# Mixed convolution kernels as rounded products over 72 rows, low parts on the vector engine, setup and anchor order changed

## The edit

- The mixing of kernels: `kernels` is loaded three times, into rows 0-7, 32-39 and 64-71 of a zeroed 72-row tile, and `att` is laid out three times before its turn. Rounded copies are made: rows 0-7 hold att hi and kernels hi, rows 32-39 att lo and kernels hi, rows 64-71 att hi and kernels lo. So one float32r matmul over 72 rows replaces each float32 matmul over 8 rows.
- The low parts of `worg` and `lora_dn` are made by VectorE, those of `kernels` by GpSimd, those of `lora_up` by GpSimd as before.
- The two layers of the mapping (`hidden`), the gelus, the attention's products and the tables are issued at other places.
- `anchors(i)` waits for `sl_sb` alone, and comes one phase later; the wait for `z2_sb` is at `conv2`, the next `slices` and `merge_w3`.

```diff
+            sp.wait_ge(s["kern_zero"], 1)
+            for k in range(3):
+                sp.dma_start(kernels[32 * k:32 * k + K1, :, :], t_in["kernels"]).then_inc(s["kernels_in"], 16)
...  ACT
-            gelu(0)
-            gelu(1)
             act.wait_ge(s["org_in"], 16)
             for c in range(4):
                 raw_hi(0, raw_org, c)
+            for r in range(R):
+                first_y_hi(r, 0)
+            gelu(0)
+            gelu(1)
+            for r in range(R):
+                first_y_hi(r, 1)
...
+            act.wait_ge(s["kernels_in"], 48)
+            for j in range(2):
+                for h in range(2):
+                    copy(kern_r[:, j, h * D:(h + 1) * D], kernels[:, j, h * D:(h + 1) * D], ACT.Copy).then_inc(s["kern_hi"], 1)
             act.wait_ge(s["dn_in"], 16)
             for c in range(4):
                 raw_hi(1, raw_dn, c)
...
+            copy(attR[:, :, :], pb[1][0:KS, 0:2 * B].rearrange("p (j b) -> p j b", j=2), ACT.Copy).then_inc(s["att_hi"], 1)
...  POOL
+            nc.gpsimd.memset(kernels[:, :, :], 0.0).then_inc(s["kern_zero"], 1)
+            for j in range(2):
+                for h in range(2):
+                    pool.wait_ge(s["kern_hi"], 2 * j + h + 1)
+                    part = slice(h * D, (h + 1) * D)
+                    lo(kern_r[64:KS, j, part], kernels[64:KS, j, part], kern_r[64:KS, j, part]).then_inc(s["kern_lo"], 1)
             for c in range(4):
-                pool.wait_ge(s["raw_hi"], c + 1)
-                lo(worg[1][:, c], raw_org[:, c, :], worg[0][:, c]).then_inc(s["org_lo"], 1)
-            for c in range(4):
-                raw_lo(1, raw_dn, c)
-            for c in range(4):
-                raw_lo(2, raw_up, c)
+                up_lo(c)
...  DVE
+            def org_lo(c):
+                dve.wait_ge(s["raw_hi"], c + 1)
+                tt(worg[1][:, c], raw_org[:, c, :], worg[0][:, c].bitcast(F32), ALU.subtract).then_inc(s["org_lo"], 1)
+            def dn_lo(c):
+                dve.wait_ge(s["raw_hi"], 4 + c + 1)
+                tt(lora_dn[1][:, c], raw_dn[:, c, :], lora_dn[0][:, c].bitcast(F32), ALU.subtract).then_inc(s["dn_lo"], 1)
             for half in range(2):
...
+                if half == 0:
+                    org_lo(0)
                 for r in range(R):
                     first_y_lo(r, half)
+                    if half == 0 and r < R - 1:
+                        org_lo(r + 1)
-            for r in range(R):
-                sum_rows(r)
             dve.wait_ge(s["att_ps"], 1)
...  reduce_max of the attention
+            for r in range(R):
+                sum_rows(r)
...  reciprocal; att three times
+            for c in range(4):
+                dn_lo(c)
             dve.wait_ge(s["kq1_hi"], 1)
...  KQ1's low part
+            dve.wait_ge(s["attT_sb"], 1)
+            dve.wait_ge(s["att_hi"], 1)
+            tt(attR[32:32 + K1, :, :], attT[32:32 + K1, :, :], attR[32:32 + K1, :, :].bitcast(F32), ALU.subtract).then_inc(s["att_lo"], 1)
             softmax0(0)
...  PE
-            hidden(0)
...
             first_conv(0)
-            pe.wait_ge(s["hid_sb"], 2)
-            hidden(1)
+            hidden(0)
...
                 first_from_y(0, r)
-            tables(0)
+                if r == 1:
+                    pe.wait_ge(s["hid_sb"], 2)
+                    hidden(1)
             for r in range(R):
                 first_from_y(1, r)
...  attention's products
+            pe.wait_ge(s["setup2_in"], 32)
+            pe.wait_ge(s["y_f"], 1)
+            tables(0)
             tables(1)
...
             def mix_kernels(j):
                 for h in range(2):
-                    mm(pb[agg_bank(j, h)][0:B, :], attT[:, j, :], kernels[:, j, h * D:(h + 1) * D], start=True, stop=True)\
+                    mm(pb[agg_bank(j, h)][0:B, :], attR[:, j, :], kern_r[:, j, h * D:(h + 1) * D], start=True, stop=True)\
                         .then_inc(s["agg_ps"], 1)
             pe.wait_ge(s["y_f"], CG)
+            pe.wait_ge(s["kern_lo"], 4)
+            pe.wait_ge(s["att_lo"], 1)
             mix_kernels(0)
             first_from_y(2, 3)
-            pe.wait_ge(s["raw_lo"], 4)
+            pe.wait_ge(s["dn_lo"], 4)
...
             def slices(i):
+                if i:
+                    pe.wait_ge(s["z2_sb"], i)
...
             def anchors(i):
                 pe.wait_ge(s["sl_sb"], i + 1)
-                pe.wait_ge(s["z2_sb"], i + 1)
...
             def conv2(i):
+                pe.wait_ge(s["z2_sb"], i)
...
             slices(0)
-            apply_w2(0, 0, phases=range(2))
+            apply_w2(0, 0, phases=range(3))
             anchors(0)
-            apply_w2(0, 0, phases=range(2, 3))
+            apply_w2(0, 0, phases=range(3, 4))
             conv2(1)
-            apply_w2(0, 0, phases=range(3, 4))
```

More of the change, by code:

```diff
@@ L112, in build @@
         raw_dn = over_wb("raw_dn", [P, 4, D], 0)
-        kernels = over_wb("kernels", [K1, 2, S * S], 8 * KB)
+        KS = 64 + K1
+        kernels = over_wb("kernels", [KS, 2, S * S], 8 * KB)
         agg_out = over_wb("agg_out", [B, 2, S * S], 16 * KB)
@@ L155, in build, with over_y1 @@
         ctx_w = over("ctx_w", [P, 2, CG, R * CO], 2 * 4 * G * P * R, YB_at[0], 4 * 4 * G * P * R)
+        def over_y1(name, shape, at, dt=F32):
+            return over(name, shape, 2 * 4 * G * P * R + at, YB_at[0], 4 * 4 * G * P * R, dt)
+        kern_r = over_y1("kern_r", [KS, 2, S * S], 8 * KB, F32R)
+        att = over_y1("att", [B, 2, 96], 4 * KB)
+        attR = over_y1("att_r3", [KS, 2, B], 5 * KB, F32R)
         fside = sb("fside", [P, CG])
@@ L175, in build @@
         att_r = sb("att_r", [B, 2])
-        att = sb("att", [B, 2, K1])
-        attT = sb("attT", [K1, 2, B])
+        attT = sb("attT", [KS, 2, B])
         ysum = sb("ysum", [P, R, GB])
@@ L202, in build @@
             tables_ps kq0_sb kq1_hi kq1_lo delta_slice_sb slice_w_hi slice_w_lo bias3_added gelu_table
-            hid_ps hid_sb att_ps att_max att_exp att_inv att_ready attT_ps attT_sb
-            bias_ps bias_sb agg_ps agg_sb org_lo raw_hi raw_lo
+            hid_ps hid_sb att_ps att_max att_exp att_inv att_ready attT_ps attT_sb att_zero kern_zero kern_hi kern_lo att_hi att_lo
+            bias_ps bias_sb agg_ps agg_sb org_lo raw_hi dn_lo up_lo
             xf0_in y0_ps y0_f y0_turned y0_hi y0_lo y_ps y_f y_turned mix_f_act mix_f_dve mix_turned y_hi y_lo ysum_done
@@ L269, in _ @@
             sp.dma_start(setup32[:, :], t_in["setup32"]).then_inc(s["setup2_in"], 16)
-            sp.dma_start(kernels[:, :, :], t_in["kernels"]).then_inc(s["kernels_in"], 16)
+            sp.wait_ge(s["kern_zero"], 1)
+            for k in range(3):
+                sp.dma_start(kernels[32 * k:32 * k + K1, :, :], t_in["kernels"]).then_inc(s["kernels_in"], 16)
             sp.dma_start(stage[:, 1, 0:3 * P], t_in["conv2"]).then_inc(s["conv2_in"], 16)
@@ L423, in _ @@
                 raw_hi(0, raw_org, c)
-            for half in range(2):
-                for r in range(R):
-                    first_y_hi(r, half)
+            for r in range(R):
[4 more added lines that the diff above has]
+                first_y_hi(r, 1)
             for j in range(2):
@@ L444, in _ @@
             act.wait_ge(s["attT_ps"], 1)
-            copy(attT[:, :, :], pb[1][0:K1, 0:2 * B].rearrange("p (j b) -> p j b", j=2), ACT.Copy).then_inc(s["attT_sb"], 1)
+            copy(attT[:, :, :], pb[1][0:KS, 0:2 * B].rearrange("p (j b) -> p j b", j=2), ACT.Copy).then_inc(s["attT_sb"], 1)
+            copy(attR[:, :, :], pb[1][0:KS, 0:2 * B].rearrange("p (j b) -> p j b", j=2), ACT.Copy).then_inc(s["att_hi"], 1)
             def agg_copy(j, h):
@@ L469, in _ @@
             h_hi(0)
-            act.wait_ge(s["raw_lo"], 8)
+            act.wait_ge(s["dn_lo"], 4)
+            act.wait_ge(s["up_lo"], 4)
             act.wait_ge(s["agg_stored"], 32)
@@ L613, in lo, with up_lo @@
                 return nc.gpsimd.tensor_tensor(dst, v, hi.bitcast(F32), ALU.subtract)
-            def raw_lo(j, raw, c):
-                pool.wait_ge(s["raw_hi"], 4 * j + c + 1)
-                lo(WA[j][1][:, c], raw[:, c, :], WA[j][0][:, c]).then_inc(s["raw_lo"], 1)
+            def up_lo(c):
+                pool.wait_ge(s["raw_hi"], 8 + c + 1)
+                lo(lora_up[1][:, c], raw_up[:, c, :], lora_up[0][:, c]).then_inc(s["up_lo"], 1)
             def h_lo(i):
@@ L627, in stage_lo @@
                    w[0][:, bass.ds(i, 1), :].rearrange("p a n -> p (a n)")).then_inc(s["stage_lo"], 1)
-            for c in range(4):
-                pool.wait_ge(s["raw_hi"], c + 1)
-                lo(worg[1][:, c], raw_org[:, c, :], worg[0][:, c]).then_inc(s["org_lo"], 1)
-            for c in range(4):
-                raw_lo(1, raw_dn, c)
-            for c in range(4):
-                raw_lo(2, raw_up, c)
+            nc.gpsimd.memset(kernels[:, :, :], 0.0).then_inc(s["kern_zero"], 1)
[4 more added lines that the diff above has]
```

(45 more changed lines are left out.)

## The computation

```python
# layer 1 and layer 3: a kernel per batch row, mixed from K=8 kernels
h = gelu(embedding @ W0 + b0); h = gelu(h @ W1 + b1)
att = softmax(h @ W2 + b2)
agg_w = einsum('bk,koi->boi', att, weight[..., 0])
agg_b = att @ bias_k
out = einsum('boi,bih->boh', agg_w, x) + agg_b[:, :, None]

# layer 0, feed-forward
base = einsum('bsi,oi->bso', x, W_org)
h = einsum('bsi,eir->bser', x, lora_down)
delta = einsum('be,bser,ero->bso', coeffs, h, lora_up)

# layer 2, feed-forward: weights from every second row (anchor)
H = einsum('btd,od->bto', x, W) + b
z = einsum('btd,dr->btr', x, A)
H_slice = H[:, anchors, :E]
delta_slice = einsum('bar,er->bae', z[:, anchors], LiMEs)
```

## Baseline

| | |
|---|---|
| median of 3 runs | 439.09 us (438.92 to 439.54) |
| the profiled execution | 440.03 us, its span 438.2 us |
| mean granted clock | 0.984 of full speed |
| TensorE busy | 425.9 us (97%) |
| VectorE busy | 258.9 us (59%) |
| ScalarE busy | 122.8 us (28%) |
| GpSimd busy | 80.8 us (18%) |
| chain that ended last | PE 80%, DVE 13%, ACT 2%, issue 2%, DMA 2% |

### Its profile

One profiled execution on the slowest core, in us unless ns is written; L12 is line 12 of the kernel. 1 busy time (PEld: TensorE's weight loads), 2 busy tenths in 40 slices (PEclk: granted clock), 3 DMA queues, 4 the chain that ended last, 5 costly groups with the idle time before them and its releaser, 6 DMA issues.

```text
span 438.2 us, 8998 instructions
## 1 busy us (share of the span) xinstructions
PE 425.9 (97%) x3640; PEld 318.5 (73%) x3640; DVE 258.9 (59%) x571; ACT 122.8 (28%) x293; POOL 80.8 (18%) x71
## 2 busy tenths in 40 slices
PE   8899999999999999999999999999999999999996
PEld 5574868868787887878878788765765658677685
DVE  3830556129026413486566765765869887777772
ACT  2444121122032014124223332311404433353240
POOL 2442530150042024010000100100000143143140
PEclk9896899999999999999999999999999999999999
DMA  8992340004001001001202014138630000011222
GB/s 272 346 368 68 84 126 21 0 15 131 0 0 49 0 0 26 1 1 60 62 17 84 22 52 129 41 100 311 137 97 2 1 0 2 1 73 49 89 82 96
DMA packets 31700, 33.06 MB, mean 75 GB/s; under 512 B 5798, under 2 KB 22566, under 8 KB 31144
## 3 DMA queue, kind: packets, MB, share of 16 engines
q1 hardware_dynamic: 31248, 31.98, 23.5%
q10 hardware_dynamic: 288, 0.57, 0.4%
q0 software_dynamic: 128, 0.00, 0.0%
HBM read 23.63 MB, written 8.91 MB: 74 GB/s over the span
## 4 chain that ended last, share of the span: by engine, by line
PE 80%; DVE 13%; ACT 2%; issue 2%; DMA 2%; SPq 1%; DVEq 0%; ACTq 0%
PE bank L1140 21%; PE bank L1142 19%; PE bank L1141 19%; PE bank L1151 5%; PE bank L1399 3%; DMA xf<-in_x 2%; PE bank L1419 2%; PE bank L1541 2%; ACT F L516 1%; PE bank L1353 1%; DVE y_lo L859 1%; DVE y_all L699 1%; DVE gate L899 1%; DVE x L718 1%; DVE F L692 1%
## 5 line engine op out<-in xcount | busy, mean ns | idle before, releaser
L1140 PE MATMUL bank<-wa_hi,y_hi 128*128 128x512 f32 x192 | 78.7, 410 | 0.0
L1142 PE MATMUL bank<-wa_hi,y_lo 128*128 128x512 f32 x192 | 75.5, 393 | 0.0
L1141 PE MATMUL bank<-wa_lo,y_hi 128*128 128x512 f32 x192 | 75.4, 393 | 0.0
L1140 PEld LDWEIGHTS bank<-wa_hi,y_hi 128*128 128x128 f32 x192 | 36.4, 190 | 15.5 <-issue 5.1
L1142 PEld LDWEIGHTS bank<-wa_hi,y_lo 128*128 128x128 f32 x192 | 36.3, 189 | 7.9
L1141 PEld LDWEIGHTS bank<-wa_lo,y_hi 128*128 128x128 f32 x192 | 36.4, 190 | 7.1 <-issue 0.2
L613 POOL TENSOR_TENSOR st_lo<-F,st_hi 128x512 fp32r<-128x512 f32 x16 | 20.6, 1291 | 94.4 <-ACT st_hi L406 94.4
L718 DVE TENSOR_TENSOR x<-bank,x 128x512 f32<-128x512 f32 (+1 forms) x48 | 32.0, 677 | 9.7 <-PE bank L1142 9.6
L734 DVE TENSOR_TENSOR F<-bank,coef 128x512 f32<-128x512 f32 x16 | 11.1, 691 | 38.1 <-PE bank L1142 38.1
L692 DVE TENSOR_TENSOR F<-bank,ctx_b 128x512 f32<-128x512 f32 x28 | 17.4, 683 | 26.6 <-PE bank L1151 26.6
L516 ACT ACTIVATE F<-bank,bias_t 128x128 f32<-128x128 f32 x80 | 21.5, 393 | 41.2 <-PE bank L1399 38.5
(11 more groups left out here) (196 smaller groups left out, 751.7 us busy)
## 6 DMA issues: line engine op xcount, KB each, us to landing
xf<-in_x SPq DMA_DIRECT2D x16, 256.0 KB, 5.3
x<-in_x SPq DMA_DIRECT2D x4, 1024.0 KB, 17.2
scratch_x<-x SPq DMA_DIRECT2D x16, 256.0 KB, 2.2
xf<-scratch_x SPq DMA_DIRECT2D x16, 256.0 KB, 3.9
out_x<-x SPq DMA_DIRECT2D x16, 256.0 KB, 2.0
x<-in_worg SPq DMA_DIRECT2D x1, 1024.0 KB, 7.5
raw_dn<-in_lora_dn SPq DMA_DIRECT2D x1, 1024.0 KB, 11.4
raw_up<-in_lora_up SPq DMA_DIRECT2D x1, 1024.0 KB, 13.9
```

The costliest lines, as they stand in the source:

```text
L1140: mm(out, lh, rh, start=first, stop=False, skip_group_check=True)
L1141: mm(out, lh, rl, start=False, stop=False, skip_group_check=True)
L1142: return mm(out, ll, rh, start=False, stop=last, skip_group_check=True)
```

## On the chip

The edit saved 0.98% of the run time.

The changed kernel takes 436.46 us at the median of 12 runs (431.4 to 440.48); the kernel before, run beside it, 438.44 us. Four of the 12 runs, 438.8 to 440.5 us at a granted clock of 0.979 to 0.984, are left out of the ratio as disturbed: it is 0.9902, with a 95% interval of 0.9874 to 0.993. That is 4.3 us of 439.09 (3.1 to 5.5). The medians of all runs differ by less, 2.0 us.

The account below looks back on a forecast made before the run. TensorE, busy for 97% of the span and running its stream in order, was taken as the bound. Savings of 4.5, 2.5 and 2.0 us (9.0) less 1.2 us of waits gave 7.8 us less: 431.3 us, range 428.8 to 434.2.

Parts of the forecast that it names:

- The mixing's passes: Setup: the mixing's two pairs of float32 matmuls, 5.46 us, become four rounded passes of 0.96 us together; 4.5 us less.
- the clock behind them: Setup, after the mixing: the granted clock holds, so 13 passes of about 0.43 us take 0.24 us; 2.5 us less.
- New waits: Setup: GpSimd's and VectorE's low parts and copies of the first mixed pair may hold TensorE; 1.2 us more.
- the forecast's 5.8 for the setup: Setup, 10 to 47 us: 4.5 us from mixing and 2.5 us from the clock, against 1.2 us of waits.
- The anchors: Layer 2: waiting for the slices alone, one phase later, takes nearly all of 0.71, 0.63 and 0.71 us idle; 2.0 us less.
- The rival: Setup: hi copy, low part and mixing end 10 us late, TensorE idles, its clock falls; about 441 us; slower given 0.04.
- The milder rival: Setup: the clock falls all the same, since other small products stay; near 434 us, no chance of its own given.

## Afterwards

### Why the prediction held in direction, with just over half of its gain

The main cause of the gain is the mixing of the kernels as four rounded products over 72 rows in place of four float32 products over 8. With the float32 products alone put back into the changed kernel, its ratio to the kernel before rose from 0.9902 to 1.0079: they cost 7.8 us. As far as the runs show, the main cause of what went missing is the preparation that these products need. A memset on GpSimd runs beside VectorE's first copies, and with that memset moved behind the copies (and the loads of the kernels behind others) the ratio fell to 0.9825, 3.4 us less. The two moves were not run apart.

- The forecast was faster, by 7.8 us, to 431.3 us (428.8 to 434.2). Measured were a median of 436.46 us, above the range, and a ratio that means 4.3 us, or 434.1 us from the 438.44 of the kernel before beside it, at the range's upper edge (434.8 from the 439.09 of before, just outside). The direction is right, and the gain is 55% of the forecast.
- *The mixing's passes, 4.5 us less, and the clock behind them, 2.5 us less.* Right. In the trace they fall from 5.46 to 1.23 us (0.96 was counted), and the stretch behind them runs at full clock, where 10 us ran at 0.50 before. The run with the float32 products put back gave 7.8 us for the two by its ratio, 5.0 us by the medians of all runs; the forecast's 7.0 lies between.
- *But the term doesn't stand alone.* With the mixing alone added to the kernel before, the ratio was 1.0023 (0.999 to 1.0055). VectorE's four low parts of the down-projection took 5.01 us beside GpSimd's of the kernels; TensorE waited 2.20 us for the table's low part behind them, and its clock fell at 37.4 us all the same. In the full change VectorE's four took 2.47 us, also beside GpSimd's, of which one then lasted 3.76 us. The forecast took for granted that the gain would come whatever the order of mapping, attention and tables. In the old order there was none; why the new one lets it through was only argued.
- *New waits, 1.2 us.* This is the term that was mis-sized, since it put the start of the kernel at nothing. It looked for the waits just ahead of the mixing, where the trace has next to none: GpSimd's four low parts took 7.47 us, not 5.0, but were done 2.0 us before TensorE came. The time goes at the very start: beside the memset of 1.84 us one of VectorE's copies takes 1.03 us where its like takes 0.20, TensorE's first products begin 0.8 us late and last 0.8 us longer (the second part not explained by the memset), and the stop behind its 222nd matmul comes later and lasts 3.11 us instead of 1.38. 6.2 us at half clock follow where there were about 3.3, and over 3 us more at 30 us. Altogether TensorE reaches the mixing 6.1 us later in this trace (39.39 against 33.26 us) and gets 7.6 us back, so 1.5 us are left of the forecast's 5.8 for the setup. The size is that of one execution: with the float32 products put back, and the same memset, a trace has TensorE there only 1.0 us later than before. The Trainium skill ("SBUF — State Buffer", "SBUF: two separate sides") says that GpSimd and VectorE share a pair of ports as "an exclusive lock, not a bandwidth split" that one instruction holds to its end. The trace agrees: the one copy ends at 5.47 us, just behind the memset's end at 5.40, and the like of it behind takes 0.20 us.
- *The anchors, 2.0 us.* Half of it came. Their 2.05 us of idle time are gone, and 0.47 us before the product of the slices' maxima with them, but the convolution of group 3 now waits for its loads (0.58 us in the changed kernel, 0.92 with the new order alone), and the slices of group 3 take 0.6 us longer. The new order of layer 2 alone, on the kernel before, gave a ratio of 0.9972 (0.9943 to 1.0001), 1.2 us; its trace says 1.0.
- *The rival, a clock that falls behind idle time and about 441 us.* What it described is in the trace, at another place and smaller: the clock is at half behind an idle stretch at 14 us, not ahead of the mixing. The milder rival, near 434 us because the clock falls all the same, came out nearest in its number (434.1), but not by its mechanism: behind the mixing the clock stayed up.

Two things stay open. The stop at the 222nd matmul ends 2.5 to 3.4 us after a load of instructions starts; why that load comes early or late, and the stop lasts 0.92 to 3.31 us, isn't settled. With the bulk loads held back it was 1.88 us and the kernel took 431.2 us, but a kernel with all loads in flight stopped for 1.90 us too, so the data in the queues is not what sets it. And why the clock falls near 30 us isn't: with the first table's small products put back to their old place the clock stayed up there, at the same time within the interval (ratio 0.9906), while in the run with held loads the same small products in one piece left it at full. The order of mapping and tables, apart from the mixing, wasn't run by itself.

### What to carry to other kernels

A product that becomes cheap asks for operands that must be made, and the making is costed where it runs, at the start of the kernel too: look at what the neighbouring engine is doing at that moment, not only at the waits around the product. Where GpSimd and VectorE are busy together and the trace shows instructions of one stretched, put a memset into a stretch in which the other is idle anyway; here this and later loads of the kernels gave 3.4 us. A term that holds within a whole change may be worth nothing alone: run it both ways, added to the kernel before and taken out of the kernel after. When a part is moved later in TensorE's stream, ask which load was hidden behind what used to follow.

### What the runs showed of the hardware

- TensorE stopped behind exactly 222 matmuls in the kernel before and in the seven others, for 0.92 to 3.31 us, wherever the small products stood. A load of instructions (0.02 MB) had started 2.5 to 3.4 us before it went on, in all eight traces. The Trainium skill ("Runtime: NRT & Kernel Launch", "Instruction fetch mechanics") says that instructions come "in 16 KiB blocks" and that the cost of crossing a boundary is mostly hidden. Here it was in the open, with the data queues at 99% of the DMA engines' time in the changed kernel, and with a DMA share of 0.36 where the bulk loads were held back.
- Behind the two shortest of these stops, 0.92 and 1.14 us, the granted clock stayed at 1.00; behind the six others, 1.38 to 3.31 us, it was at half for a few us (0.52 from 14.64 to 18.20 us with the loads held back, 0.50 from 17.20 to 23.40 us in the changed kernel).
- Four VectorE subtractions of 128x512 took 5.01 us beside GpSimd's of 8x512 in one kernel and 2.47 us beside them in another, in which one of GpSimd's lasted 3.76 us in place of 1.28. So either engine can be the one that waits.
- The spread between runs of one kernel went with the granted clock in several kernels: with the loads held back, 430.4 and 430.8 us at 1.0 and 433.1 at 0.992; with float32 mixing put back, 436.1 us at 0.992 and 448.7 at 0.969. With the mixing alone it did not: 440.8 us at 0.991 and 437.9 at 0.987.
- A float32 matmul over 8 rows and 512 columns took 0.93 us at full clock (1.86 us for two), a rounded one over 72 rows 0.31 us (0.61 for two), and one over 128 rows 0.24 in a long row of them.
